# A Mamba layer: scans over pairs of states in a shared ring, C products on two engines, B and C spread by DMA

### What is the reference?

```python
proj = jnp.einsum('blh,eh->bel', x, Win)
hs, gate = (proj[:, :DI], proj[:, DI:])
hs = conv(hs, Wconv); hs = _silu(hs + bconv[None, :, None])      # 4 taps over time
ssm_p = jnp.einsum('bdl,pd->blp', hs, Wx)
dt_in, Bm, Cm = (ssm_p[..., :R], ssm_p[..., R:R + N], ssm_p[..., R + N:])
dt = jax.nn.softplus(jnp.einsum('blr,dr->bld', dt_in, Wdt) + bdt)
A = -jnp.exp(A_log)
dA = jnp.exp(A[None, :, None, :] * dt[:, :, :, None])
dBu = dt[:, :, :, None] * Bm[:, None, :, :] * hs[:, :, :, None]
def step(h, inp):
    dA_t, dBu_t, C_t = inp
    h = dA_t * h + dBu_t
    y = jnp.einsum('bdn,bn->bd', h, C_t)
    return (h, y)
_, ys = jax.lax.scan(step, h0, xs)
y = ys + hs * D[None, :, None]
y = y * _silu(gate)
return jnp.einsum('bdl,hd->blh', y, Wout)
```

### What does the change do?

`ring` of six slots, each of two states x 512, takes the place of the two `db` buffers and of `hc`, and holds the layer norm's rows and the softplus's scratch outside the loop. A unit is now a pair of states (64 in a turn). ScalarE writes both exponentials of a pair, from the second time step on, and a memset leaves the first step of each zero, so that one scan of 1024 runs over both. The scan reads its B product from the slot. Units 0, 2 and 4 of a channel tile are scanned in place in the slot, and GpSimd multiplies them by C; the other five are scanned into PSUM and VectorE multiplies them into the slot. GpSimd also makes u. B and C go by DMA to `bc_rows` in DRAM and come back in eight DMAs, each of four rows to all 128 partitions. The dt matmuls and the softplus stand in one piece behind the x projection.

```diff
@@ -995,13 +995,18 @@
+SLOTS = 6
+POOL_UNITS = (0, 2, 4)
...
-        ln = Columns(st, ps, ident, eps, xT)
+        ring = st.sb("ring", [P, SLOTS, 2, T])
+        ln = Columns(st, ps, ident, eps, xT, xn=ring[:, 4:6, :, :].rearrange("p s n t -> p (s n) t"))
...
+        bc_rows = nc.dram_tensor("bc_rows", (B, 2 * NS, T), F32, kind="Internal").ap()
-        db = [st.sb("db0", [P, 4, T]), st.sb("db1", [P, 4, T])]
-        soft = db
-        x = db[0]
-        hc = ln.xn
+        soft = [ring[:, 2 * g:2 * g + 2, :, :].rearrange("p s n t -> p (s n) t") for g in range(2)]
+        x = soft[0]
...
-        NU = DC * NS
-        NB = 2 + 2 * NS
+        PU = NS // 2
+        NU = DC * PU
+        NP, NV = len(POOL_UNITS), PU - len(POOL_UNITS)
+        def weighted_before(k, pool_side):
+            return sum((j % PU in POOL_UNITS) == pool_side for j in range(k))
+        def slot(k):
+            return ring[:, k % SLOTS, :, :]
+        def da(k):
+            return ps[:, 2 + 2 * (k % 2):4 + 2 * (k % 2), :]
...
+            def spread(b):
+                sp.wait_ge(ssm_moved, 1 + 2 * b + 1)
+                sp.dma_start(bc_rows[b], bc).then_inc(bc_stored, 16)
+                sp.wait_ge(bc_stored, 1 + 16 * (b + 1))
+                for g in range(NS // 4):
+                    for n in (4 * g, NS + 4 * g):
+                        sp.dma_start(bcs[:, n:n + 4, :],
+                                     bc_rows[b, n:n + 4, :].rearrange("(o n) t -> o n t", o=1)
+                                     .to_broadcast([P, 4, T])).then_inc(bcs_in[g], 16)
+
             with sp.Fori(0, B - 1) as b:
+                spread(b)
                 sp.wait_ge(summed, 1 + NU * (b + 1))
                 sp.dma_start(ln.xn[:, :, :], rows_of(x_in, b + 1)).then_inc(rows_in, 16)
                 sp.dma_start(x[:, :, :], rows_of(x_in, b)).then_inc(x_in_s, 16)
                 sp.wait_ge(added, 1 + TT * b + TT)
                 sp.dma_start(rows_of(x_out, b), x[:, :, :]).then_inc(x_out_s, 16)
...
@@ -1071,16 +1101,38 @@
-                pool.wait_ge(ssm_moved, 1 + NB * b + NB)
-                for d in range(DC):
+
+                def times_hs(d):
+                    pool.wait_ge(dt_ready, 1 + 2 * b + 2)
+                    pool.tensor_tensor(u[:, d % 2, :], dt[:, d, :], hs[:, d, :], ALU.mult).then_inc(u_ready, 1)
+
+                def times_b(q):
+                    d, g = q // 4, q % 4
+                    if d == 0:
+                        pool.wait_ge(bcs_in[g], 1 + 32 * (b + 1))
                     pool.wait_ge(u_ready, 1 + DC * b + d + 1)
-                    for g in range(NS // 4):
-                        k = 4 * d + g
-
-                        pool.wait_ge(scanned, 1 + NU * b + max(4 * (k - 1), 0))
-                        pool.tensor_tensor(db[k % 2][:, :, :],
-                                           u[:, d % 2, :].rearrange("p (a t) -> p a t", a=1).to_broadcast([P, 4, T]),
-                                           bcs[:, 4 * g:4 * g + 4, :], ALU.mult).then_inc(db_ready, 1)
+                    pool.wait_ge(summed, 1 + NU * b + max(2 * q + 2 - SLOTS, 0))
+                    s = 2 * q % SLOTS
+                    pool.tensor_tensor(ring[:, s:s + 2, :, :].rearrange("p s n t -> p (s n) t"),
+                                       u[:, d % 2, :].rearrange("p (a t) -> p a t", a=1).to_broadcast([P, 4, T]),
+                                       bcs[:, 4 * g:4 * g + 4, :], ALU.mult).then_inc(db_ready, 1)
+
+                def times_c(q):
+                    for k in (2 * q, 2 * q + 1):
+                        if k % PU in POOL_UNITS:
+                            n = NS + 2 * (k % PU)
+                            pool.wait_ge(scanned, 1 + NU * b + k + 1)
+                            pool.tensor_tensor(slot(k), slot(k), bcs[:, n:n + 2, :], ALU.mult).then_inc(weighted_p, 1)
+
+                pool.wait_ge(bcs_in[0], 1 + 32 * (b + 1))
+                times_hs(0)
+                for q in range(NU // 2):
+                    times_b(q)
+                    if q % 4 == 2 and q // 4 + 1 < DC:
+                        times_hs(q // 4 + 1)
+                    if q:
+                        times_c(q - 1)
+                times_c(NU // 2 - 1)
...
@@ -1097,41 +1149,36 @@
-                act.wait_ge(hc_ready, 1 + NU * b)
                 act.wait_ge(scanned, 1 + NU * b)
                 act.wait_ge(x_out_s, 1 + 16 * b)
-                for k in range(NB):
-                    act.wait_ge(ssm_psum, 1 + NB * b + k + 1)
-                    bank = ps[:, 2 + k % 4, :]
-                    src, dst = ((bank, dt_in), (bank[0:2 * NS, :], bc), (bank, bcs[:, max(k - 2, 0), :]))[min(k, 2)]
+                for k, (src, dst) in enumerate(((ps[0:2 * NS, 2, :], bc), (ps[:, 3, :], dt_in))):
+                    act.wait_ge(ssm_psum, 1 + 2 * b + k + 1)
                     act.activation(dst, src, ACT.Copy).then_inc(ssm_moved, 1)
...
-                        k = NS * d + n
-                        act.wait_ge(scanned, 1 + NU * b + max(k - 1, 0))
-                        act.activation(ps[:, 2 + k % 2, :], dt[:, d, :], ACT.Exp,
-                                       scale=neg_a[:, d, n:n + 1]).then_inc(da_ready, 1)
...
+                    act.wait_ge(dt_psum, 1 + DC * b + d + 1)
+                    act.activation(dt[:, d, :], ps[:, 6 + d % 2, :], ACT.Identity, bias=bdt[:, d:d + 1]).then_inc(dt_z, 1)
+                for g in range(2):
+                    act.wait_ge(dt_z, 1 + DC * b + 4 * (g + 1))
+                    act.activation(soft[g], dt[:, 4 * g:4 * g + 4, :], ACT.Abs).then_inc(dt_abs, 1)
+                for g in range(2):
+                    act.wait_ge(dt_abs, 1 + 2 * b + g + 1)
+                    act.activation(soft[g], soft[g], ACT.Exp, scale=-1.0).then_inc(dt_e, 1)
+                for g in range(2):
+                    act.wait_ge(dt_e, 1 + 2 * b + g + 1)
+                    act.activation(soft[g], soft[g], ACT.Ln, bias=1.0).then_inc(dt_log, 1)
+                act.wait_ge(da_cleared, 1 + b + 1)
+                act.wait_ge(a_ready, 2)
+                for k in range(NU):
+                    d, j = k // PU, k % PU
+                    act.wait_ge(dt_ready, 1 + 2 * b + d // 4 + 1)
+                    act.wait_ge(scanned, 1 + NU * b + max(k - 1, 0))
+                    for i in range(2):
+                        last = act.activation(da(k)[:, i, 1:], dt[:, d, 1:], ACT.Exp,
+                                              scale=neg_a[:, d, 2 * j + i:2 * j + i + 1])
+                    last.then_inc(da_ready, 1)
+                    if j == 4:
+                        act.wait_ge(gate_psum, 1 + DC * b + d + 1)
+                        act.activation(gate[:, d, :], ps[:, (d + 1) % 2, :], ACT.Copy).then_inc(gate_moved, 1)
...
@@ -1160,40 +1207,35 @@
-                for k in range(NB):
...
-
-                        last = pe.matmul(bank, ident[0:2 * NS, k - 2:k - 1].to_broadcast([2 * NS, P]), bc,
-                                         start=True, stop=True)
+                for k, (lo, hi) in enumerate(((RK, RK + 2 * NS), (0, RK))):
+                    for c in range(DC):
+                        last = pe.matmul(ps[0:hi - lo, 2 + k, :], w_x[:, c, lo:hi], hs[:, c, :],
+                                         start=(c == 0), stop=(c == DC - 1))
                     last.then_inc(ssm_psum, 1)
...
+                pe.wait_ge(ssm_moved, 1 + 2 * b + 2)
+                for d in range(DC):
+                    pe.wait_ge(dt_z, 1 + DC * b + max(d - 1, 0))
+                    pe.matmul(ps[:, 6 + d % 2, :], w_dt[:, d * P:(d + 1) * P], dt_in,
+                              start=True, stop=True).then_inc(dt_psum, 1)
                 for d in range(DC):
                     pe.wait_ge(y_read, 1 + DC * b + max(d - 1, 0))
-                    for n in range(NS):
-                        if n == 4:
-                            pe.wait_ge(gate_moved, 1 + DC * b + d)
-                            pe.wait_ge(dt_z, 1 + DC * b + DC)
+                    pe.wait_ge(gate_moved, 1 + DC * b + d)
+                    for j in range(PU):
+                        if j == 2:
+                            pe.wait_ge(y_read, 1 + DC * b + d)
...
-                        pe.wait_ge(hc_ready, 1 + NU * b + k + 1)
-                        pe.matmul(ps[:, d % 2, :], ident, hc[:, k % 4, :],
-                                  start=(n == 0), stop=(n == NS - 1)).then_inc(summed, 1)
+                        k = PU * d + j
+                        if j in POOL_UNITS:
+                            pe.wait_ge(weighted_p, 1 + NP * DC * b + weighted_before(k + 1, True))
+                        else:
+                            pe.wait_ge(weighted_v, 1 + NV * DC * b + weighted_before(k + 1, False))
+                        for i in range(2):
+                            last = pe.matmul(ps[:, d % 2, :], ident, slot(k)[:, i, :],
+                                             start=(j == 0 and i == 0), stop=(j == PU - 1 and i == 1))
+                        last.then_inc(summed, 1)
```

(83 more changed lines are left out.)

### What did one profiled run look like?

How to read it: one execution, slowest core, us unless ns; L and a number is a source line. 1 busy time by engine, 2 the same in 40 slices (tenths; PEclk the granted TensorE clock), 3 DMA queues, 4 the chain that set the end, 5 groups by cost and what they waited for, 6 DMA issues and landing times. The chain is left out here.

```text
span 5893.8 us, 55128 instructions
## 1 busy us (share of the span) xinstructions
PE 4612.4 (78%) x14273; PEld 2260.9 (38%) x14288; DVE 3170.0 (54%) x4919; ACT 1929.8 (33%) x3258; POOL 1475.1 (25%) x1108
## 2 busy tenths in 40 slices
PE   4646523387786887967799999999998578999996
PEld 2223211122222322322355455455454445555553
DVE  7883386629859559397454454453553472222222
ACT  1221244433343243332353353353452102222221
POOL 1110035305325135053000000000000055665663
PEclk8778767668989979989999999999999579999998
DMA  1002400010000000000300100100000207888876
GB/s 51 21 7 99 154 8 29 22 66 0 22 0 0 22 0 0 22 0 14 120 1 22 37 1 22 37 1 22 29 1 20 110 1 184 193 203 199 200 148 154
DMA packets 158707, 330.19 MB, mean 56 GB/s; under 512 B 11440, under 2 KB 46896, under 8 KB 155312
## 3 DMA queue, kind: packets, MB, share of 16 engines
q1 hardware_dynamic: 115504, 227.23, 11.7%
q0 software_dynamic: 43008, 100.69, 8.8%
HBM read 239.01 MB, written 88.87 MB: 56 GB/s over the span
## 5 line engine op out<-in xcount | busy, mean ns | idle before, releaser
L1195 PE MATMUL ps<-mb_ln_xn,ident 128*128 128x512 f32 x1024 | 593.1, 691 | 311.0 <-DVE mb_ln_xn L1234 310.4
L1081 POOL TENSOR_TENSOR mb_db<-mb_u,mb_bcs 128x2048 f32<-128x2048 f32 x128 | 578.3, 4519 | 1017.3 <-DVE mb_u L1222 640.6
L1228 DVE TENSOR_TENSOR_SCAN ps<-ps,mb_db 128x512 f32<-128x512 f32 x512 | 620.2, 1212 | 19.1 <-POOL mb_db L1081 19.1
L1832 POOL TENSOR_SCALAR rt_at_row<-rt_count,rt_slot_row 128x128 f32<-128x128 f32 x128 | 83.0, 666 | 2039.8 <-DVE rt_entry L2071 2039.3
L1130 ACT ACTIVATE ps<-mb_dt,mb_neg_a 128x512 f32<-128x512 f32 x512 | 353.4, 691 | 570.1 <-DVE ps L1228 570.0
L2326 PE MATMUL ps<-sp_w_gu,sp_xgT 128*128 x1536 | 529.2, 488 | 1.6 <-issue 0.8
L1195 PEld LDWEIGHTS ps<-mb_ln_xn,ident 128*128 128x128 f32 x1024 | 177.0, 207 | 722.6 <-DVE mb_ln_xn L1234 652.5
L1556 PE MATMUL ps<-ca_pT,ca_v 128*128 128x512 f32 (+3 forms) x1024 | 410.9, 526 | 0.6 <-ACT ca_pT L1453 0.5
L1442 ACT ACTIVATE ca_prob<-ps,ca_ntop,ca_q_scale 128x640 f32<-128x640 f32 (+3 forms) x256 | 267.4, 1045 | 418.7 <-DVE ca_ntop L1643 342.9
L2344 PE MATMUL ps<-sp_w_d,sp_hidT 96*128 x768 | 361.2, 593 | 0.0
L2255 POOL DMA_INDIRECT out_rows<-sp_y,sp_out_idx x192 | 308.1, 1605 | 176.7 <-POOL sp_out_idx L2249 161.9
(11 more groups left out here) (390 smaller groups left out, 7575.5 us busy)
## 6 DMA issues: line engine op xcount, KB each, us to landing
sp_w_gu<-in_guT SPq DMA_DIRECT2D x64, 768.0 KB, 6.8
sp_w_d<-in_downT SPq DMA_DIRECT2D x64, 384.0 KB, 8.8
sp_parts<-out_rows SPq DMA_DIRECT2D x8, 1024.0 KB, 7.4
tm_x_rows<-in_x SPq DMA_DIRECT2D x4, 1024.0 KB, 5.3
residual<-tm_x SPq DMA_DIRECT2D x4, 1024.0 KB, 4.4
ma_ln_xn<-residual SPq DMA_DIRECT2D x4, 1024.0 KB, 6.5
ma_memoryT<-in_ctxT SPq DMA_DIRECT2D x4, 1024.0 KB, 5.3
ma_memory<-in_ctx SPq DMA_DIRECT2D x4, 1024.0 KB
```

The source lines that it names most:

```text
L1081: pool.tensor_tensor(db[k % 2][:, :, :], u[:, d % 2, :].rearrange("p (a t) -> p a t", a=1).to_broadcast([P, 4, T]), bcs[:, 4 * g:4 * g + 4 ...
L1195: pe.matmul(ps[:, d % 2, :], ident, hc[:, k % 4, :], start=(n == 0), stop=(n == NS - 1)).then_inc(summed, 1)
L1228: dve.tensor_tensor_scan(ps[:, 4 + k % 3, :], ps[:, 2 + k % 2, :], db[k // 4 % 2][:, k % 4, :], 0.0, ALU.mult, ALU.add).then_inc(scanned, 1)
```

### How fast was the old version?

| | before |
|---|---|
| time, median of 3 runs | 5894.11 us (5874.98 to 5899.65) |
| the profiled execution's own time | 5895.6 us |
| its span in the profile | 5893.8 us |
| mean granted TensorE clock | 0.887 |
| TensorE busy | 4612.4 us (78%) |
| VectorE busy | 3170.0 us (54%) |
| ScalarE busy | 1929.8 us (33%) |
| GpSimd busy | 1475.1 us (25%) |

### What happened to the run time?

New time over old: 0.9597, so faster.

The changed kernel takes 5650.34 us (median of 4 runs, 5648.57 to 5651.71) against 5887.84 us before (median of 4 runs, 5874.98 to 5899.65): ratio 0.9597, 95% interval 0.9574 to 0.9620. The profiled executions span 5646.8 and 5893.8 us, 247.0 us apart, and the stages ahead of and behind the Mamba stage have kept their times, so the 247 us are four turns' worth.

What follows compares the result with a forecast made beforehand. GpSimd was taken to bound the loop narrowly, saving 28 us a turn, and scans to begin 36 us earlier; together 64 us a turn, 257 for four turns, giving 5637 us, between 5570 and 5745.

Steps and rivals of the forecast that it cites:

- the state loop, 28 us a turn: State loop: first scan to last finish was to take 218 us instead of 246.7, 28 us less per turn.
- The spread leaves TensorE and ScalarE: Ahead of the loop: B and C spread by DMA; dt and softplus, no longer woven in, end near 2084 us.
- 36 us a turn ahead of the loop: Stretch ahead of the loop: scans were to begin near 2093 us instead of 2129.88, 36 us earlier.
- The spread by DMA takes 35 to 46 us and may set the start: Ahead of the loop: eight 1 MB spreads take 46 us at a weight load's rate, perhaps 35, ending at 2083 to 2093.
- The store ahead of the spread, taken as 4 us: Ahead of the loop: the store of bc to DRAM before the eight spreads, taken as 4 us.
- GpSimd becomes the loop's limit, narrowly, at 26.6 us a channel tile and 218 us a turn: State loop: GpSimd needs 26.1 us a tile, 26.6 with waits, against VectorE's 25; 218 us a turn with the ends.
- VectorE's tile costs 25 us: State loop: eight pair scans at 2.3 us, five C products at 1.2 and 0.75 us make 25 us a tile.
- TensorE at half clock in the loop: State loop, rival: TensorE's matmuls at half clock stretch the loop to 320 us, about 6045 us in all; chance of slower 0.04.

### Why was the prediction right?

Forecast were 5637 us and a gain in two places: the stretch from the x projection to the first scan, 36 us a turn, and the state loop, 28 us a turn. Measured were 5650 us, and by the traces 143 us in four turns ahead of the loop (35.7 a turn) and 104 us in the four loops (26 a turn). The main cause of the gain is the spread of B and C by DMA, with dt and softplus in one piece beside it: with these over the old loop the kernel took 5749.15 us, 0.978 of before (126 us by the medians), and the first scan came 47 us after the x projection began, against 72 or 95 us before. The rest is the new loop, 220.6 us against 246.7. One step of the forecast, the time that the DMA spread takes, was wrong, and the size of the gain ahead of the loop was right by luck.

- *The spread leaves TensorE and ScalarE.* Right. With B and C spread by matmuls again, in the old order, the changed kernel took 5784.49 us; with the new order of dt and softplus kept and the spread by matmuls behind it, 5829.23 us. The new order without the DMA does not pay.
- *36 us a turn ahead of the loop.* The size held as a mean, by luck: two errors cancel. The forecast read the stretch from one turn, the third, in which TensorE's granted clock was at 0.50 from 18 us after the x projection began; there 95 us became 48, a gain of 47. In two of the four turns of that run the clock fell only after 45 us, the stretch had been 72 us, and the gain was 24. The forecast for the new stretch, 58 us, was 10 us too long. Its own readings came to 36.9 and 28.7 us a turn, 262 us for four turns, of which its sum used 257.
- *The spread by DMA takes 35 to 46 us and may set the start.* Wrong. 8.4 MB came in about 20 us, 424 GB/s on average over the full slices. The forecast took the 23.2 us from issue to landing of a 4 MB weight load as that load's own time; it had waited behind other loads in a queue that moved 381 to 434 GB/s. The store ahead of the spread, taken as 4 us, landed in 1.6 us. The softplus sets the start: it ended 42 us after the x projection began, the forecast had 49, and 2 MB more through the queue moved nothing (first scan after 47.3 to 48.1 us, 5650.14 us in one run).
- *GpSimd becomes the loop's limit, narrowly, at 26.6 us a channel tile and 218 us a turn.* Right. Tiles close every 27.1 us, loops take 220.6 us; GpSimd works 144.1 us of a stretch of 150, VectorE 135.9. The missing half microsecond lies in the three C products, 2.35 us each instead of 2.26, and in GpSimd's waits for TensorE's sums, 1 us a tile instead of half. With two C products instead of three on GpSimd the limit went back to VectorE, 146.4 of 150 us, and the loop shrank by 4.5 us only; the ratio was 0.9593 beside 0.9597.
- *VectorE's tile costs 25 us.* Right for this split: VectorE is busy 196.5 us in a loop, 24.6 us a tile. It would not have held without the split: with all C products on VectorE the loop took 241.5 us, of the 26 us gained in a loop only 5 were left. Pairs put a product straight behind the scan that it reads, which costs 0.35 us a unit, or 22 us in the 64 units of such a loop. How much of the rest is u's and how much the pairs' was not tried.
- *TensorE at half clock in the loop*, the way to a slower kernel, did not come about: the granted clock was 0.89 to 0.91 over the new loops, 0.91 to 0.94 over the old ones.

### What carries over to other kernels?

Where a copy to all partitions occupies the engines of the critical chain, a DMA broadcast through DRAM can hide wholly behind the work that goes on; what it must beat is the chain beside it, here the 42 us from the x projection to the end of the softplus. Before charging one stretch's gain to every turn of a loop, read the stretch in several turns: here it was 95 us in two and 72 in the others, with the same instructions. The time from issue to landing of one load is no rate when other loads stand ahead of it in the queue; read what the queue moved in that stretch. When work is split between two engines that are within 6% of each other, moving one more piece only changes which one limits; and when instructions are fused to be fewer, see whether the consumer still has something to run between producer and use.

### What did the runs show of the hardware?

- A DMA broadcast of 8 KB to each of 128 partitions, 64 KB of DRAM read 128 times over, ran at 390 to 470 GB/s in slices of 1 us, 424 GB/s on average. The Trainium skill, "DMA: Bandwidth & Descriptors", section "Where 436 GB/s comes from", puts the ceiling on the SBUF side at 435 GB/s and says that for transfers between HBM and SBUF the HBM side, about 358 GB/s, binds. A note just above it, in the Trainium skill's section "Bandwidth" of that page, gives a core about 358 GB/s when both cores of an HBM domain stream; here one core runs the program. The average of this trace stays under the first figure; the second does not bind these loads, nor the 4 MB loads of before (381 to 434 GB/s), and the measurement decides.
- TensorE's granted clock fell from 2.4 to 1.2 GHz ahead of every loop of the four traces read for it, at different moments. In before it fell while TensorE was busy almost without a break with matmuls that contract over 32 rows, about 2 us into them in turn 3, about 29 us in turn 2. With most of the spread set behind a pause of 11 us it fell as the pause began and stood at 0.50 through the 48 us of matmuls after it, and the clock averaged 0.63 over the stretch. In the changed kernel it stood at 0.50 for 30 us in which TensorE was busy for 4.9, while the softplus chain set the start of the loop. What decides when it falls and comes back stays open.
- A VectorE product that reads the scan just ahead of it, and is waited for by the next scan, costs about 0.35 us more a unit than a scan and a product that don't depend on each other (3.68 against 3.33 us a unit).
- Scans of 1024 elements cost VectorE the same in place in SBUF as into PSUM (2277 and 2296 ns), with GpSimd busy beside it.
